# Attention layer with Fourier feed-forward on 8 cores: residual sums and feed-forward as one product of 256 columns, groups 1 and 2 with one set of maxima, and a new order table

## The chip, the cores and the metric

The kernel runs as one program on the 8 NeuronCores of one Trainium2 chip. No core waits for another. The metric is the device time of the slowest core in microseconds (us), and a kernel's time is the median of its runs.

## The reference

`x` holds 4 sequences of 1024 tokens with 128 features, in fp32. Two residual steps are computed:

```python
x = x + attn(layernorm(x))   # 16 heads of 8 dims, rotary, causal softmax, then @ out_w + out_b
x = x + ffn(layernorm(x))    # Re(ifft(fft(x) @ w)) + bias, w complex, 128 x 128
```

Transform, complex matrix and inverse transform are linear, so the feed-forward is one real 128 x 128 matrix. The kernel calls it `mffn` and computes it on the chip from the transform tables `dc`, `dsn`, `dns` and the weights `wr`, `wi`.

## The kernel before

Two cores share a sequence. Each has all 1024 keys (8 tiles of 128) and 512 queries (`NQ`), half the rows of every tile, so that the causal work is equal. The first 20 us load, normalise, project and rotate keys and queries, and cut each fp32 value into three bf16 parts. The 16 heads are worked on in 4 groups of 4 (`HG = 4`).

For each group there are these kinds of work. A letter of `TABLE` stands for each, and the text writes a piece as letter, group and number (S3.9 is the tenth score item of group 3):

- M, "max" (`max_scores`, L715 and L724, and `take_max`, L1145): TensorE multiplies queries by keys into PSUM, and VectorE takes the maximum of each row. There are 9 pieces in a group. They rotate through two places in PSUM (`M_RING = 2`).
- R, "rows" (`cut_max`, `turn_rows`, L734, L1026, L491): when a set of key tiles has all its maxima, GpSimd cuts them into three parts (4 small operations), TensorE transposes them, ScalarE copies them out, and two small DMAs lay them into six rows of `q`. The scores of that set wait for these DMAs.
- S, "scores" (`turned_scores`, L749 and L761, `weights_out`, L1003): the transposed scores with the maximum already subtracted by the product itself, then exp on ScalarE into `pr`. Until the last M they use single banks; after it (`LATE`) an item of two banks is one exp of up to 1024 columns.
- V, "values" (L779): values times weights, fp32, four heads side by side.
- T, "turned outputs" (L788, L1159, L1160): a group's outputs are transposed and divided by the sums of their weights.
- w is a warm-up product, v, k and f belong to projections, parts and the feed-forward matrix.

`TABLE` is one list for all engines. TensorE, VectorE and ScalarE each go through it in that order (`ORDER`), so a piece that waits on one engine holds all behind it on this engine. GpSimd goes through the sets in order (`for g, n in SETS`), and SyncE issues the DMAs in its own fixed order.

`SETS_OF` says which key tiles of a group are one set. Before, every group has two sets, the tiles 0 to 3 (`LOW`) and 4 to 7 (`HIGH`), with one R each. A set of `LOW` has 3 S items, a set of `HIGH` has 7.

After the last group: its outputs are taken in two halves of 256 queries. For each half `turn_last`, normalise, `turn_attention` (L878), copy `aT`, `residual` (L808, the rows `xo` times the identity into PSUM), `project_attention` (L884, `aT` times `wo` added to it), statistics on VectorE (L1187, L1190), root on ScalarE, reciprocal, `yn`, a transpose of it (L902), a copy `ynT` (L1055), the product with `mffn` (L906) and the last addition (L1211). `xo` had the biases added by GpSimd in the main part (L572).

Of the kernel before, what the change touches and what calls it, by code (L numbers as in the profile page):

```python
# [8 lines left out]
ALU = mybir.AluOpType  # L9
# [48 lines left out]
SETS_OF = [[LOW, HIGH], [LOW, HIGH], [HIGH, LOW], [HIGH, LOW]]  # L58
# [75 lines left out]

def half_tiles(half):
    return range(LAST_HALVES[half].start // P, LAST_HALVES[half].stop // P)
# [28 lines left out]
def value_banks(g, n):  # L165
# [11 lines left out]
KINDS = {"M": "max", "R": "rows", "S": "scores", "V": "values", "T": "turned outputs", "v": "project", "k": "select", "f": "feed"}  # L177
COUNTS = {"M": [len(u) for u in UNITS], "R": [len(sets) for sets in SETS_OF], "S": [len(i) for i in SCORE_ITEMS],
          "V": [len(steps) for steps in STEPS_OF], "T": [1] * (HG - 1), "v": [2], "k": [PARTS], "f": [4]}


def _order():
    left = {letter: [(KINDS[letter], g, n) for g, count in enumerate(COUNTS[letter]) for n in range(count)] for letter in KINDS}
    out = []
    for letter in TABLE.replace(" ", ""):
# [5 lines left out]
        if what == "values" and g < HG - 1 and n == len(STEPS_OF[g]) - 1:  # L191
# [8 lines left out]
S_AT = {w: n for n, w in enumerate(x for kind, g, n in ORDER if kind in ("rows", "scores")  # L200
                                   for x in ([(kind, g, n)] if kind == "rows" else [(kind, g, b) for b in SCORE_ITEMS[g][n]]))}
# [11 lines left out]
def _banks():  # L213
# [3 lines left out]
    for at, (what, g, n) in enumerate(ORDER):  # L217
# [10 lines left out]
        elif what in ("rows", "scores"):  # L228
            uses = [(what, g, n)] if what == "rows" else [(what, g, b) for b in SCORE_ITEMS[g][n]]
# [10 lines left out]
    return bank, after, near, far, s_before  # L240


BANK_OF, FREE_AFTER, NEAR, FAR, S_BEFORE_LATE = _banks()
# [5 lines left out]
LAST_WARM = 1, 2, 3  # L249


def build(nc, x_keys, x_own, first_in, sel_in, late_in_, bias_in, rope_in_, identb_in, mask_k, mask_q, ones_in, k_scr, q_scr, out):
    with ExitStack() as ctx:
# [26 lines left out]
        mffn = sb("mffn", [P, D])  # L280
# [31 lines left out]
        yn = sb("yn", [P, QT, D])  # L312
        ynT = sb("ynT", [P, NQ])
# [3 lines left out]
        shift3 = sb("shift3", [P, 2])  # L317
# [13 lines left out]
        SUM_BANK = [NEAR, FAR]  # L331
        TURNED = Y_BANK = [S_BANK[0], S_BANK[1]]
        A_BANK = [NEAR + 1, FAR + 1]
# [57 lines left out]
        own_biased = sem("own_biased")  # L391
        ring_filled = sem("ring_filled")
# [15 lines left out]
        shift3_done = sem("shift3_done")  # L408
        yn0_done = sem("yn0_done")
        yn1_done = sem("yn1_done")  # L410
        y_turned = sem("y_turned")
        ynT_done = sem("ynT_done")
        ffn_done = sem("ffn_done")
# [111 lines left out]
        def _(pool):  # L525
# [17 lines left out]

            steps = [0]
# [21 lines left out]
            for g, n in SETS:  # L566
                cut_max(g, n)
                if (g, n) == (0, 1):
# [7 lines left out]
        def _(pe):  # L576
# [94 lines left out]
            def ffn_transform(i):  # L671
                pe.wait_ge(late_done, 48)
                weights, tables = ((wr, wi), (wi, wr))[i], ((dc, dsn), (dc, dns))[i]
                for j in range(2):
                    mm = pe.matmul(ps[:, fb, i * D:(i + 1) * D], weights[j], tables[j], start=(i == 0 and j == 0), stop=(j == 1),
                                   skip_group_check=True)
                mm.then_inc(ffn_a, 1)
# [6 lines left out]
            def values_bias():  # L684
# [3 lines left out]
                pe.matmul(ps[:, fb, 3 * D:4 * D], bvw[:], wo, start=True, stop=True, skip_group_check=True).then_inc(bias_row, 1)  # L688
# [47 lines left out]
            key_halves = [slice(0, QB), slice(QB, P)]  # L736

# [57 lines left out]
            def turn_last(half):  # L795

                pe.wait_ge(s_read, len(S_AT))
                pe.wait_ge(ring_read, len(RING_AT))
                pe.wait_ge(oraw_last, half + 1)
                for j, at in tiles(half):  # L800
                    mm = pe.transpose(ps[:, TURNED[half], at], oraw[:, (HG - 1) % 2, j * P:(j + 1) * P], ident)
                mm.then_inc(last_turned, 1)

            def residual(half):

                pe.wait_ge(own_biased, 1)
                for j, at in tiles(half):
                    pe.matmul(ps[:, SUM_BANK[half], at], ident, xo[:, j, :], start=(j % 2 == 0), stop=False, skip_group_check=True)  # L808
# [5 lines left out]
            for at, (what, g, n) in enumerate(ORDER):  # L814
# [488 lines left out]
```

## Time and profile before

| | us |
|---|---|
| median of 3 runs | 96.02 (95.93 to 98.18) |
| the profiled execution, time | 96.84 |
| its span, first to last instruction of the slowest core (core 7) | 94.8 |
| spans of the 8 cores | 92.4 to 94.8 |
| busy: TensorE 82.9, VectorE 64.8, ScalarE 62.2, GpSimd 18.4 | |

Span and time are of one execution: 2.0 us of its time lie outside the span. It was 0.8 us longer than the median. A busy TensorE is not TensorE at its peak, since its matmuls overlap and their ends are modelled.

### The profile page before, as it was taken

The numbers are of one execution on the slowest core, as the hardware profiler recorded it, in microseconds if no ns is written. First come the engines' busy times: TensorE is split into PE (matmuls) and PEld (weight loads), VectorE is DVE, ScalarE is ACT, GpSimd is POOL, SyncE is SP. The second block draws the span as 40 slices with busy tenths as digits, with TensorE's granted clock in tenths as the row PEclk, the third lists the DMA queues.
The fourth block names the chain that finished last, engine by engine and source line by source line (L and its number), as shares of the span: only waits on it lengthen the run. The fifth ranks groups of instructions, "written<-read, shape, count | busy, mean of one in ns | idle before, by whom it ended". The sixth has DMA issues, their size and how long they took to land.

```text
span 94.8 us, 3378 instructions; the slowest of 8 cores (92.4 to 94.8 us)
## 1 busy us (share of the span) xinstructions
PE 82.9 (87%) x1439; PEld 45.2 (48%) x1439; DVE 64.8 (68%) x120; ACT 62.2 (66%) x125; POOL 18.4 (19%) x49
## 2 busy tenths in 40 slices
PE   4995999999988992799989899999999999999660
PEld 1312423563356640354555455445556566767240
DVE  3986298999999799377898989998750100214730
ACT  5036846875532740576877986899689999992610
POOL 7960018036300713000300033000320000000000
PEclk9999999999999999958999999999999999999999
DMA  0979996654452332331000000000000000000012
GB/s 21 227 242 280 209 233 189 191 154 118 109 168 76 110 103 70 121 119 67 3 8 8 0 7 1 1 0 7 3 10 0 10 0 7 7 0 0 0 43 68
DMA packets 7259, 7.08 MB, mean 75 GB/s; under 512 B 1410, under 2 KB 5698, under 8 KB 7246
## 3 DMA queue, kind: packets, MB, share of 16 engines
q1 hardware_dynamic: 7246, 6.88, 25.7%
q8 instruction: 11, 0.18, 0.8%
q14 instruction: 2, 0.02, 0.2%
HBM read 4.80 MB, written 2.03 MB: 72 GB/s over the span
## 4 chain that ended last, share of the span: by engine, by line
PE 52%; DMA 17%; ACT 11%; DVE 7%; SPq 6%; issue 3%; DVEq 0%
PE ps L779 18%; PE ps L749 13%; DMA q<-rows_out 8%; ACT pr L1003 6%; PE ps L715 5%; DMA xk<-in_x_keys 5%; DMA q_scr<-qparts 5%; PE ps L761 2%; PE ps L605 2%; PE ps L788 2%; SPq L480 2%; SPq L474 2%; PE ps L906 2%; SPq L484 2%; ACT xn L926 1%
## 5 line engine op out<-in xcount | busy, mean ns | idle before, releaser
L1145 DVE TENSOR_REDUCE negm<-ps 128x2 f32<-128x1024 f32 (+3 forms) x48 | 43.1, 952 | 4.8 <-PE ps L715 2.1
L1003 ACT ACTIVATE pr<-ps 128x512 f32<-128x512 f32 (+2 forms) x66 | 38.2, 637 | 10.6 <-PE ps L749 5.5
L779 PE MATMUL ps<-pr,vpad 128*32 128x256 f32 (+3 forms) x384 | 22.0, 337 | 0.2 <-issue 0.2
L749 PE MATMUL ps<-q,kb 51*64 51x256 bf16 (+7 forms) x384 | 15.7, 255 | 4.1 <-DMA q<-rows_out 2.4
L715 PE MATMUL ps<-kb,q 64*64 64x512 bf16 (+3 forms) x200 | 15.9, 341 | 0.5 <-DVE negm L1145 0.4
L749 PEld LDWEIGHTS ps<-q,kb 51*64 51x64 bf16 (+1 forms) x384 | 8.8, 107 | 10.7 <-issue 3.6
L779 PEld LDWEIGHTS ps<-pr,vpad 128*32 128x32 f32 x384 | 9.4, 110 | 6.1 <-issue 1.8
L1159 DVE RECIPROCAL rden<-ps 128x16 f32<-128x16 f32 (+1 forms) x5 | 1.2, 238 | 14.2 <-PE ps L788 12.0
L581 PE MATMUL ps<-warm 128*128 128x512 bf16 x26 | 9.4, 481 | 1.3 <-DVE warm L1082 1.2
L715 PEld LDWEIGHTS ps<-kb,q 64*64 64x64 bf16 x200 | 5.8, 108 | 8.7 <-issue 6.0
L561 POOL CAST mcut<-negm 128x8 bf16<-128x8 f32 x8 | 1.5, 189 | 39.2 <-DVE negm L1153 31.4
L724 PE MATMUL ps<-mk,mq 64*64 64x128 bf16 x128 | 6.6, 225 | 0.0
L761 PE MATMUL ps<-mq,mk 64*64 64x128 bf16 (+1 forms) x160 | 6.5, 207 | 0.0
L581 PEld LDWEIGHTS ps<-warm 128*128 128x128 bf16 x26 | 2.7, 114 | 5.7 <-issue 2.5
L539 POOL TENSOR_TENSOR krest<-kprod,kparts 128x256 f32<-128x256 f32 x4 | 2.6, 669 | 11.5 <-ACT kparts L941 11.5
L601 PE MATMUL ps<-xnT,first 128*128 128x512 f32 x8 | 4.1, 618 | 0.0
L724 PEld LDWEIGHTS ps<-mk,mq 64*64 64x64 bf16 x128 | 4.0, 112 | 0.0
L761 PEld LDWEIGHTS ps<-mq,mk 64*64 64x64 bf16 x160 | 3.8, 107 | 0.1
L626 PE MATMUL ps<-kparts,sel 128*64 128x512 bf16 x24 | 3.6, 389 | 0.0
L951 ACT ACTIVATE kb<-ps,first 115x512 bf16<-115x512 f32 x4 | 2.5, 682 | 0.8 <-PE ps L626 0.8
L1084 DVE MEMSET kb<- 128x3072 f32 x1 | 2.6, 2618 | 0.6 <-issue 0.6
L919 ACT ACTIVATE rstd<-mv,eps 128x4 f32<-128x4 f32 x2 | 0.6, 290 | 3.5 <-DVE mv L1074 3.5
(94 smaller groups left out, 93.0 us busy)
## 6 DMA issues: line engine op xcount, KB each, us to landing
kb<-k_scr SPq DMA_DIRECT2D x12, 96.0 KB
rope<-in_rope SPq DMA_DIRECT2D x2, 512.0 KB, 6.9
k_scr<-kparts SPq DMA_DIRECT2D x2, 288.0 KB, 3.7
q<-q_scr SPq DMA_DIRECT2D x6, 96.0 KB
xk<-in_x_keys SPq DMA_DIRECT2D x2, 256.0 KB, 3.8
late<-in_late SPq DMA_DIRECT2D x1, 384.0 KB, 5.1
k_scr<-kparts SPq DMA_DIRECT2D x2, 192.0 KB, 2.9
q_scr<-qparts SPq DMA_DIRECT2D x1, 288.0 KB, 3.1
```

The lines of the kernel that those rows point to most:

```text
L539: pool.tensor_tensor(krest[:, half, c], kprod[:, half, 0, c], kparts[:, half, 0, c], ALU.subtract).then_inc(k_rested, 1)
L581: pe.matmul(ps[:, bank, :], warm[:, 0:P], warm[:], start=True, stop=True)
L601: pe.matmul(ps[:, K_BANK[half][j], :], wq[:, 2 + j, :], xnT[:, half * HALF:(half + 1) * HALF], start=True, stop=True).then_inc(k_projected, 1)
L626: mm = pe.matmul(ps[r * HALF_ROWS:(r + 1) * HALF_ROWS, SEL_K_BANK[j], :], sel[:, 1, a, 2 * r + j, SEL_COLUMNS[r]], kparts[:, half, a, :], ...
L715: mm = pe.matmul(ps[j * QB:(j + 1) * QB, bank + r, at:at + n], q[HALF_AT[r], 2 * g + j, x * QB:(x + 1) * QB], kb[HALF_AT[r], c // HALF, 2 ...
L724: mm = pe.matmul(ps[j * QB:(j + 1) * QB, bank + r, at:at + P], mq[mask_rows(r), 0:QB], mk[mask_rows(r), :], start=False, stop=True, skip_g ...
L749: mm = pe.matmul(ps[keys, bank, col:col + q1 - q0], kb[at, kt // HT, 2 * g + j, k0:k0 + QB], q[at, 2 * g + j, q0:q1], start=(col == 0), st ...
L761: mm = pe.matmul(blocks[:, two[0]:two[-1] + 1:max(two[-1] - two[0], 1), :], mk[at, keys], mq[at, 0:len(two) * QB], start=False, stop=True, ...
L779: mm = pe.matmul(ps[VC * e:VC * (e + 1), bank, q0:q1], vpad[:, kt, g * HPG + e, :], pr[:, EXP_AT[g, n] % P_RING, at:at + q1 - q0], start=( ...
L1003: act.activation(pr[:, at:at + len(banks), columns], ps[:, bank:bank + len(banks), columns], ACT.Exp, scale=SCALE).then_inc(s_read, len(ba ...
L1084: dve.memset(kb[:, :, 2:, :].bitcast(F32), 0.0).then_inc(kb_zeroed, 1)
L1145: ins = dve.tensor_reduce(negm[:, g, int(k0 > 0), :, x:x + 1], ps[:, bank:bank + 2, col:col + keys], AX_X, ALU.max, negate=True)
```

## The change

1. The last part. With `centred`, a copy of `dc` whose first row is zero, `mffn` removes the mean by itself, so for a sum s (input, attention and biases) the result is s + bf + (s times `mffn`) / deviation. The own rows are transposed once in the main part (new piece O, `turn_own`, copy `xoT`). `residual` multiplies them by `wide_in` = [identity, `mffn`], and `project_attention` multiplies `aT` by `wide_out` = [`wo`, `wo` times `mffn`], both 256 columns into one bank. Then statistics, root, reciprocal and one multiply-add per tile give the result. `yn`, its transposes, `ynT` and the last product are gone.
2. New constants: GpSimd makes `centred` and the identity and `wo` halves of the wide operands ahead of its first `cut_max`; TensorE transposes `wo` and multiplies it by `mffn`, ScalarE copies both.
3. GpSimd adds the biases to `xo` after the first `cut_max` instead of after the second. The bias row now also waits for ScalarE's copy of the new product.
4. Groups 1 and 2 have one set of all 8 tiles, with one R, 9 S and 9 V instead of 10 each.
5. `turn_last(0)` becomes a piece L of the table, ahead of S3.9. `turn_attention(0)` and `residual(0)` come ahead of the last V. The load of ScalarE's table for the root comes behind the copy of `aT` of the first half. One warm-up product instead of six remains in the last part.
6. `TABLE` is new.

```diff
-SETS_OF = [[LOW, HIGH], [LOW, HIGH], [HIGH, LOW], [HIGH, LOW]]
+SETS_OF = [[LOW, HIGH], [ALL], [ALL], [HIGH, LOW]]
+OWN_BIASED_AFTER = (0, 0)
 TABLE = (
-    "M Mvk Mkk Mw MwR Mv M Mff MfSf MS MRw MSVw MV MSw MSV MS MSVR MSV MSV MSVR MS MSV MSVV MS MSV MSVVS "
-    "MVR MSV MS MVS MSV MSV MSVV MRS MVSVTRS MVSSSSVVVRSS SVVTVVSSSVVV VSSSVVSTVVVV")
+    "M Mv Mkkk M MwwR Mv M Mff MfS MfS MR MV MSV MOV MSww MS MSV MS MVS MVwRS MVS MV MVV MSw MS MSVS MVS "
+    "M MSVwR MSV MSV MSV MSV MSVVS MTSVR MSSVSSSVVVVR SSSVVTVSSSVV VSSVSVVVTLSV VV")
-LAST_WARM = 1, 2, 3
+LAST_WARM = 1
...
+            pool.wait_ge(late_done, 48)
+            pool.tensor_copy(centred[:], dc).then_inc(constants_done, 1)
+            pool.tensor_copy(wide_in[:, 0, :], ident).then_inc(constants_done, 1)
+            pool.tensor_copy(wide_out[:, 0, :], wo).then_inc(constants_done, 1)
+            pool.wait_ge(constants_done, 3)
+            pool.memset(centred[0:1, :], 0.0).then_inc(constants_done, 1)
...
             for g, n in SETS:
                 cut_max(g, n)
-                if (g, n) == (0, 1):
+                if (g, n) == OWN_BIASED_AFTER:
                     pool.wait_ge(xo_in, 16)
                     pool.wait_ge(bias_ready, 1)
...
+                pe.matmul(ps[:, fb, 0:D], woT[:], mffn, start=True, stop=True, skip_group_check=True)
+                pe.matmul(ps[:, fb, D:2 * D], bvw[:], wo, start=True, stop=True, skip_group_check=True).then_inc(bias_row, 1)
...
+            def turn_own():
+                bank = free_bank(("own", 0, 0))
+                pe.wait_ge(own_biased, 1)
+                for j in range(QT):
+                    mm = pe.transpose(ps[:, bank, j * P:(j + 1) * P], xo[:, j, :], ident)
+                mm.then_inc(s_filled, 1)
...
+                    if (g, n) == (HG - 1, len(STEPS_OF[HG - 1]) - 1):
+                        turn_attention(0)
+                        residual(0)
                     values(g, n)
...
+            turned_out(0)
+            bring_table(ACT.Sqrt)
+            last_out(1)
+            turned_out(1)
...
                 elif what == "feed" and n == 3:
-                    dve.wait_ge(bias_row, 1)
-                    dve.tensor_tensor(bo, bo, ps[:, FFN_BANK, 3 * D:4 * D], ALU.add).then_inc(bias_ready, 1)
+                    dve.wait_ge(w_product_out, 1)
+                    dve.tensor_tensor(bo, bo, ps[:, FFN_BANK, D:2 * D], ALU.add).then_inc(bias_ready, 1)
...
+                dve.tensor_tensor(sums_biased[:, last_tiles(half), :], sums(half)[:, :, 0, :],
+                                  bf.rearrange("p (o d) -> p o d", o=1).to_broadcast([P, 2, D]), ALU.add)
...
+                for t in half_tiles(half):
+                    ins = dve.scalar_tensor_tensor(out=xo[:, t, :], in0=sums(half)[:, t % 2, 1, :], scalar=rs3[:, t:t + 1],
+                                                   in1=sums_biased[:, t, :], op0=ALU.mult, op1=ALU.add)
+                ins.then_inc(result_done, 1)
+            last_normalize(1)
+            last_stats(0)
+            last_result(0)
+            last_stats(1)
+            last_result(1)
```

## Rows read from the trace of the kernel before

**Rows 1.** Spans and mean granted TensorE clock, of two cores.

```profile
core 2: 93.4 us, clock 1.000
core 7: 94.8 us, clock 0.980
```

**Rows 2.** Busy time by stretch, core 7: length, TensorE, weight loads, VectorE, ScalarE, GpSimd, clock.

```profile
38.40:70.40 32.00, 30.38 (x726) 16.25 (x726) 27.44 (x34) 25.91 (x54) 3.13 (x16) 0.95 0.08 25
70.40:82.70 12.30, 12.07 (x337) 8.17 (x328) 0.90 (x4) 11.95 (x16) 0.78 (x4) 1.00 0.02 3
82.70:92.60 9.90, 7.82 (x74) 5.32 (x66) 4.53 (x20) 4.91 (x13) 0.00 (x0) 1.00 0.05 14
```

**Rows 3.** Timeline of VectorE, core 7: start, us, operation [idle before it, releaser].

```profile
31.03 0.17 DVE L1153 TENSOR_TENSOR negm<-negm 128x8 f32<-128x8 f32 x1
31.58 0.29 DVE L1170 TENSOR_TENSOR biases<-biases,ps 128x128 f32<-128x128 f32 x1 [0.38 <-PE ps L688]
...
41.27 2.42 DVE L1145 TENSOR_REDUCE negm<-ps 128x2 f32<-128x1024 f32 x3 [0.56 <-PE ps L724]
44.26 1.23 DVE L1145 TENSOR_REDUCE negm<-ps 128x2 f32<-128x1024 f32 x1 [0.56 <-PE ps L724]
...
69.13 1.23 DVE L1145 TENSOR_REDUCE negm<-ps 128x2 f32<-128x1024 f32 x1 [0.30 <-PE ps L724]
```

**Rows 4.** Timeline of GpSimd, core 7.

```profile
24.00 0.19 POOL L561 CAST mcut<-negm 128x8 bf16<-128x8 f32 x1 [1.02 <-DVE negm L1145]
...
31.26 0.19 POOL L561 CAST mcut<-negm 128x8 bf16<-128x8 f32 x1 [6.25 <-DVE negm L1153]
...
32.23 1.27 POOL L572 TENSOR_TENSOR xo<-xo,biases 128x512 f32<-128x512 f32 x1
```

**Rows 5.** The chain that ended last, in order of time: start, us, what.

```profile
27.43 3.14 DMA q<-rows_out
...
33.67 4.65 DMA q<-rows_out
```

**Rows 6.** Timeline of TensorE, core 7, in the main part.

```profile
38.36 0.41 PE L749 MATMUL ps<-q,kb 64*64 64x256 bf16 x8 [2.19 <-DMA q<-rows_out]
...
68.63 0.39 PE L715 MATMUL ps<-kb,q 64*64 64x512 bf16 x4
...
82.21 1.29 PE L779 MATMUL ps<-pr,vpad 128*32 128x128 f32 x32
...
83.80 0.43 PE L779 MATMUL ps<-pr,vpad 128*32 128x128 f32 x8
```

**Rows 7.** Busy time of one stretch, core 2; columns as in rows 2.

```profile
38.40:41.00 2.60, 2.05 (x52) 1.08 (x49) 2.36 (x2) 2.40 (x6) 0.00 (x0) 1.00 0.33 106
```

**Rows 8.** The same stretch on core 7.

```profile
38.40:41.00 2.60, 2.48 (x37) 0.96 (x41) 1.23 (x1) 2.10 (x4) 0.00 (x0) 0.79 0.35 113
```

**Rows 9.** Timeline of ScalarE, core 7.

```profile
76.84 5.87 ACT L1003 ACTIVATE pr<-ps 128x1024 f32<-128x1024 f32 x7
82.76 0.37 ACT L1034 COPY oraw<-ps 128x256 f32<-128x256 f32 x1
83.15 1.28 ACT L914 ACT_TABLE_LOAD   x1
84.44 0.20 ACT L914 ACTIVATE table_probe<-vpad 128x1 f32<-128x1 f32 x1
```

**Rows 10.** The chain that ended last: fp32 products, and the last part.

```profile
10.25 0.87 PE ps L601 x2
...
84.87 0.45 PE ps L808 x4
...
86.68 0.51 DVE st L1187 x2
...
92.11 0.42 DVE xo L1211
```

**Rows 11.** Groups of instructions with their shapes: count, busy us, mean ns, idle before.

```profile
L1107 DVE SCALAR_TENSOR_TENSOR ps<-ps,first,rope 128x512 f32<-128x512 f32 x2 | 1.5, 754 | 1.9 <-PE ps L601 1.9
```

More of the change, by code:

```diff
@@ L227, in _banks @@
             ring += 1
-        elif what in ("rows", "scores"):
-            uses = [(what, g, n)] if what == "rows" else [(what, g, b) for b in SCORE_ITEMS[g][n]]
+        elif what == "last":
+            bank[what, g, n], after[what, g, n] = slots.pop(0)
+        elif what in ("rows", "own", "scores"):
+            uses = [(what, g, n)] if what != "scores" else [(what, g, b) for b in SCORE_ITEMS[g][n]]
             if at < LATE_FROM:
@@ L239, in _banks @@
                 slots.append((first, ("s", s)))
-    return bank, after, near, far, s_before
-BANK_OF, FREE_AFTER, NEAR, FAR, S_BEFORE_LATE = _banks()
+    for n, (first, free) in enumerate(slots):
+        bank["tail", 0, n], after["tail", 0, n] = first, free
+    return bank, after, s_before
+BANK_OF, FREE_AFTER, S_BEFORE_LATE = _banks()
 FIRST = 6 * D + 6
@@ L330, in build @@
         LAST_PV = [PV_BANK, S_BANK[2]]
[L331 to L333 removed]
+        TURNED = [BANK_OF["last", 0, 0], BANK_OF["tail", 0, 0]]
+        A_BANK = [bank + 1 for bank in TURNED]
+        SUM_BANK = [PV_BANK, BANK_OF["tail", 0, 1]]
         x_in = [sem("x_in0"), sem("x_in1")]
@@ L795, in turn_last, with turn_attention @@
             def turn_last(half):
[L797 to L798 removed]
+                bank = free_bank(("tail", 0, 0) if half else ("last", 0, 0))
                 pe.wait_ge(oraw_last, half + 1)
                 for j, at in tiles(half):
[L801 removed]
+                    mm = pe.transpose(ps[:, bank, at], oraw[:, (HG - 1) % 2, j * P:(j + 1) * P], ident)
                 mm.then_inc(last_turned, 1)
             def residual(half):
[L806 removed]
+                if half == 0:
+                    pe.wait_ge(s_read, S_AT["own", 0, 0] + 1)
+                else:
+                    free_bank(("tail", 0, 1))
+                for j, _ in tiles(half):
+                    pe.matmul(ps[:, SUM_BANK[half], j % 2 * 2 * D:(j % 2 + 1) * 2 * D], xoT[:, j * P:(j + 1) * P],
+                              wide_in[:].rearrange("p w d -> p (w d)"), start=(j % 2 == 0), stop=False, skip_group_check=True)
+            def turn_attention(half):
+                pe.wait_ge(attn_done, half + 1)
                 for j, at in tiles(half):
[L808 removed]
+                    mm = pe.transpose(ps[:, A_BANK[half], at], attn[:, j, :], ident)
+                mm.then_inc(a_turned, 1)
             pe.wait_ge(zeroed, 2)
@@ L1174, in _ @@
                     normalize(g, BANK_OF[what, g, n], range(QT)).then_inc(ring_read, 1)
-            def sums(half):
-                return ps[:, SUM_BANK[half], 0:2 * P].rearrange("p (j d) -> p j d", d=D)
-            for half in range(2):
-                dve.wait_ge(last_turned, half + 1)
-                normalize(HG - 1, TURNED[half], half_tiles(half)).then_inc(attn_done, 1)
+                elif what == "last":
+                    last_normalize(0)
             def last_stats(half):
```

124 lines of the change are left out of this document (51 added, 73 removed).

## The prediction

> **What bounds the kernel now.** I read the spans of the cores first: the slowest core lost some TensorE clock and the core at full clock is 1.4 us shorter [rows 1]. So I follow the slowest core, and keep in mind that part of its time is clock.
>
> Then the busy time by stretch [rows 2] and the timelines of the engines, to see who waits for whom. Three stages matter.
>
> From 38.4 to 70.4 us VectorE takes maxima. It works 27.4 of 32.0 us, TensorE 30.4, ScalarE 25.9. A maximum of full width takes 1.23 us and they follow each other [rows 3], so VectorE sets the pace wherever TensorE delivers in time. Where it does not, a row of the timeline has idle time before it.
>
> From 70.4 to 82.7 us TensorE (12.07) and ScalarE (11.95 of 12.3) are both full: the scores and values that were left over when the last maximum was taken. ScalarE needs 5.87 us for five full and two half exps, 0.98 us for a full one [rows 9].
>
> From 82.7 us a chain of small steps crosses the engines and ends with the addition at 92.53 [rows 10]; 2.3 us later the output has landed and the span ends.
>
> **The change, part by part.** I take its stages in order of time, each against the profiled execution.
>
> *Constants on GpSimd.* Three copies of 128 columns and a small fill come ahead of the first cut. The addition of 512 columns took 1.27 us, so 0.3 us each is my estimate, 1.0 us in all. GpSimd idled 1.02 us right there [rows 4]. A remainder of 0.1 us would delay the first rows DMA only if SyncE were ready, but that one stood behind other issues until 27.43 [rows 5]. I take 0, at most 0.3.
>
> *Bias row and second cut.* This is the wait that the change adds. Before, the second cut started at 31.26, just after the joining of the maxima at 31.03 to 31.20 [rows 3, 4]. After the change GpSimd first waits for `bias_ready` and adds `xo`, and only then cuts. `bias_ready` now needs, in order: the new copy and product for `wo`, ScalarE's two exps of S0.0, its copy of the product (about 32.6), and VectorE, which takes M1.0 first (31.6 to 32.85) and then the bias row (0.29). That is 33.2, where before it was 31.87 [rows 3]. Then 1.27 us of addition, and the cut, whose four operations took the 0.97 us from 31.26 to the start of the addition [rows 4]: 35.5 instead of 32.2.
>
> Who is behind it: TensorE waits in R0.1 with M1.2 queued behind. Its own work ends near 32.9, so it stands still for about 2.7 us, and VectorE, done with M1.1 at 34.4, for 1.7 us. The rows DMA starts at 36.2 instead of 33.67. Before it took 4.65 us, behind loads still under way, and the first one 3.14 [rows 5]; the later start meets less of them. It lands at 39.3 to 40.9. Before TensorE got going at 38.36 after waiting 2.19 us [rows 6]. But the new table puts more ahead of the waiting S0.3 (M1.5, O, V0.2), so that the old stall shrinks to 0 to 1.5 us. M1.2 to M1.5 then run on VectorE from 36.1 to 41.15. M1.6, which started at 41.27 before [rows 3], starts at 41.15 if nothing else comes, and at 42.5 if TensorE falls to its lower clock after the wait. That it may is shown by core 7: after its wait the granted clock was 0.79 for 2.6 us, a mixture of 2.4 and 1.2 GHz, with 37 matmuls; core 2 at full clock did 52 [rows 7, 8]. I take 41.85: **+0.6 us** (-0.1 to +1.3).
>
> *Maxima from M1.6 to M3.8.* Same maxima, same widths. VectorE idled six times from 44.26 to 69.13, 2.28 us in all (the first and the last of them stand in the rows) [rows 3]. The 0.56 us at 44.26 come from the lower clock and go. Of the other 1.72 us I expect 0.4 back: single sets save one score item and one rows piece per group, 0.3 to 0.6 us of TensorE each, but the table places 13 score items between M2.5 and M3.7 as before, and 2.1 us of TensorE work behind M3.6 and 2.0 us behind M3.7 where a maximum lasts 1.23. So **-0.95 us** (-2.3 to 0). M3.8, issued at 68.63 before [rows 6], moves to 68.3.
>
> *What is left at M3.8.* Counted from the two tables: before, S2.6 to S2.9 are left of group 2, two of them half items, 3.0 full exps (256, 512, 512 and 256 columns per bank). After, S2.4 to S2.8, five full ones. Group 3 is the same in both. Two more exps are 1.96 us of ScalarE; before, S2.5 was still in its queue at M3.8 and took 1.0 us of this stage, now the queue is nearly empty. So the end of S3.8's exp, 82.1 before (82.71 less 0.6 for S3.9's half exp [rows 9]), comes **+1.0 us** later relative to M3.8 (+0.5 to +1.9). TensorE has 256 columns more of values and about as little room.
>
> *The last part, counted from the end of S3.8's exp.* Before, the statistics of the first half start at +4.6 and the last addition ends at +10.4 [rows 9, 10]. After:
>
> - ScalarE copies `oraw` (0.37 [rows 9]) to +0.4. TensorE can transpose only then, and S3.9 comes behind it (L takes a bank pair out of the rotation, so S3.9 also needs the pair of S3.8). L and S3.9 end at +1.1.
> - V3.7 and V3.8 to +2.2 (V3.6 to V3.8 took 1.29 [rows 6]), `turn_attention(0)` to +2.5.
> - `residual(0)`: 0.45 us for two tiles of 128 columns before [rows 10]. fp32 columns cost the same in a wide product: 0.87 us for one of 512 [rows 10]. So 0.86, to +3.2, and V3.9 behind it (0.43 [rows 6]) to +3.65.
> - ScalarE: copy `aT` to +3.0, table load 1.28 us and probe as in rows 9, so the copy of the second half, ready at +3.65, starts at +4.4 and ends at +4.75. Before it started at +2.45.
> - `turn_last(1)`, `residual(1)` 0.86 and `project_attention(0)` 0.86 follow each other in TensorE's queue: +6.8. That is 2.2 us later than before.
> - VectorE: statistics and variances 0.78, the new addition 0.43 (the width of the old one [rows 10]; it covers ScalarE's root), reciprocal 0.2, two multiply-adds. For these, 754 ns at 512 columns [rows 11] gives 0.35 each, since 1.04 ns a column leaves 0.2 fixed. All twice: 4.1 us, where before 5.85 us were needed. A gain of 1.75 us.
>
> Together the end is at +10.9 against +10.4: **+0.5 us** (-0.6 if L and S3.9 find more room and V3.9 less, +1.2). The five warm products taken out cost nothing while TensorE keeps its clock. The new constants' products (0.5 us of TensorE) lie in the stall of the second cut.
>
> *Two rules of the Trainium skill, beside the sum.* For the wide product: "Larger matmuls are more efficient than smaller matmuls, when possible" (Perfetto Trace Analysis, Optimizing Tensor Performance, Matmuls). The trace has 0.44 us per 256 fp32 columns either way; by the rule the end would come up to 0.8 us earlier, and the trace decides against it. For the table load: the page ScalarE: Activation LUTs, What ACT_TABLE_LOAD costs, has a drain of 1.38 us behind the 1.28 us of the load. Here it would stand in the path of the second half, and the time would be 98.6.
>
> **Sum.** +0.6 - 0.95 + 1.0 + 0.5 = +1.15 us: span 95.95, time of that execution 98.0. Against the median of 96.02: **97.2 us**.
>
> **The rivals.**
>
> *Slower, by the second cut.* The wait for `bias_ready` puts TensorE on its lower clock on every core and the rows land late. M1.6 starts at 42.5 (+1.3), and the six idle times give back nothing but the 0.56: +1.3 - 0.56 + 1.0 + 0.5 = +2.25, 98.3 us. It decides as soon as TensorE waits longer in R0.1 than core 7 did at 38.36 (2.19 us). For it: the chain above has no slack on VectorE. Against it: O and M1.5 are ahead of the DMA wait.
>
> *Faster, by the last part.* If TensorE reaches `project_attention(0)` no later than before, the 1.75 us stand alone: -0.35 + 1.0 - 1.75 = -1.1, 94.9 us. It needs the wide products beside waits. Against it: the table load and three wide products in one queue.
>
> *Faster, by that and the maxima.* If the idle times of VectorE also vanish (-2.28 instead of -0.95): 93.6 us. For it: several places of the new table have no work behind a maximum.
>
> *The table switch drains.* In the trace the probe runs 0.01 us after the load [rows 9], so no drain is seen. If ScalarE did wait 1.4 us there, 98.6 us.
>
> **How the numbers follow.** Chances: forecast 0.43, slower by the cut 0.24, faster by the last part 0.15, faster by both 0.15, drain 0.03. The forecast's own range is 96.0 to 98.0. The range over all is 94.0 to 98.8: it leaves out half of the fastest case and the worst ends of the sum. About 2%, 1.9 us, is what a measurement of this kernel can tell from no change. Below 94.1 lies the fastest case and a little: 0.17. Above 97.9 lie the two slower cases, of which a part stays below: 0.25. Within: 0.58.
>
> **What would show it.** A row of TensorE at R0.1 with over 2 us idle before it; GpSimd's second cut at about 34.5; M1.6 at about 41.9; fewer and shorter idle times of VectorE before M3.8; ScalarE's full exps from M3.8 on two more; the table load before the second copy of `oraw`; statistics of the first half 6.8 us after S3.8's exp and 4.1 us from there to the end. I am wrong if GpSimd cuts the second set before 33 us, or if the statistics start under 5.5 us after that exp.

## The result and the profile of the changed kernel

The changed kernel is slower: 98.97 us in the median of four runs (98.57 to 100.06), against 95.97 (95.66 to 98.18) for the kernel before on the same chip. The ratio is 1.031, with an interval of 1.025 to 1.037. The forecast was 97.2, the range 94.0 to 98.8. A comparison uses undisturbed executions alone, which is why a ratio can differ a little from the quotient of two medians.

The profiled execution of the changed kernel took 98.75 us, that of the kernel before 96.84. The first was 0.2 us below its kernel's median, the second 0.8 above it. So the profiles can show 1.9 us of a loss of 3.0.

Read first the spans and clocks of the cores. This view shows core, span, mean granted TensorE clock:

```profile
core 0: 96.4 us, clock 0.963
core 3: 95.2 us, clock 0.979
core 6: 96.6 us, clock 0.963
core 7: 95.1 us, clock 0.975
```

Before, cores at full clock were among them and were the shorter ones [rows 1]. Now no core is above 0.981, and the shortest of the eight spans is 95.1 us. The page says where the clock is lost; this is its line of 40 slices, 2.4 us each:

```profile
PEclk9999999999999975589999999999999999999999
```

The dip is around 34 to 44 us. Between 36 and 41 us the granted clock was 0.50 to 0.68 on all eight cores; before, four cores had 0.72 to 0.89 there and four had 1.00. A value of 0.50 is the lower level, 1.2 of 2.4 GHz, all the time. That stretch on core 6, columns as in rows 2:

```profile
36.00:41.00 5.00, 5.00 (x72) 2.64 (x68) 3.67 (x4) 0.79 (x3) 0.00 (x0) 0.50 0.17 48
```

TensorE is busy in all 5.00 us, but with 72 matmuls only, and VectorE in 3.67 of 5.00. Here a full TensorE row beside an idle VectorE is a slow clock, not much work.

What set it off starts on GpSimd. Its timeline on core 6, to be held against [rows 4]:

```profile
22.91 0.30 POOL L558 COPY centred<-late 128x128 f32<-128x128 f32 x1
...
23.74 0.20 POOL L563 MEMSET centred<- 1x128 f32 x1
23.89 0.18 POOL L582 CAST mcut<-negm 128x8 bf16<-128x8 f32 x1
...
32.98 1.26 POOL L593 TENSOR_TENSOR xo<-xo,biases 128x512 f32<-128x512 f32 x1 [8.09 <-DVE biases L1209]
34.18 0.19 POOL L582 CAST mcut<-negm 128x8 bf16<-128x8 f32 x1
```

The constants come ahead of the first cut and cost nothing: it starts at 23.89, before at 24.00. The second cut starts at 34.18 where it started at 31.26, since GpSimd now first waits for the bias row and adds it to `xo`. TensorE on core 6:

```profile
33.35 0.41 PE L740 MATMUL ps<-kb,q 64*64 64x512 bf16 x4 [0.92 <-DMA kb<-k_scr]
...
35.25 0.28 PE L759 MATMUL ps<-identb,mcut 128*24 128x128 bf16 x1 [1.43 <-POOL mcut L585]
35.46 0.64 PE L740 MATMUL ps<-kb,q 64*64 64x512 bf16 x4
36.03 1.08 PE L811 MATMUL ps<-pr,vpad 128*32 128x256 f32 x8
```

TensorE waits twice: 0.92 us in M1.1 for the second half of the keys, then 1.43 us in R0.1 for the cut. Eight matmuls lie between. From R0.1 on the clock is low: four products of 512 columns take 0.64 us at 35.46, where they took 0.41 at 33.35, and eight value products take 1.08 us. Core 0, whose clock between 36 and 41 us was 0.50 as well, had only the wait for the cut:

```profile
34.96 0.28 PE L759 MATMUL ps<-identb,mcut 128*24 128x128 bf16 x1 [2.27 <-POOL mcut L585]
```

On the eight cores the wait in R0.1 was 1.43 to 2.53 us; three of them had waited 0.20 to 0.92 us for the keys before it. VectorE on core 6, against [rows 3]:

```profile
31.03 0.17 DVE L1185 TENSOR_TENSOR negm<-negm 128x8 f32<-128x8 f32 x1
...
32.56 0.28 DVE L1209 TENSOR_TENSOR biases<-biases,ps 128x128 f32<-128x128 f32 x1
33.87 1.23 DVE L1177 TENSOR_REDUCE negm<-ps 128x2 f32<-128x1024 f32 x1 [1.04 <-PE ps L749]
36.15 1.23 DVE L1177 TENSOR_REDUCE negm<-ps 128x2 f32<-128x1024 f32 x1 [1.05 <-PE ps L740]
37.95 1.29 DVE L1177 TENSOR_REDUCE negm<-ps 128x2 f32<-128x768 f32 x2 [0.57 <-PE ps L749]
39.84 1.23 DVE L1177 TENSOR_REDUCE negm<-ps 128x2 f32<-128x1024 f32 x1 [0.61 <-PE ps L740]
42.05 4.84 DVE L1177 TENSOR_REDUCE negm<-ps 128x2 f32<-128x512 f32 x6 [0.97 <-PE ps L749]
46.92 0.17 DVE L1185 TENSOR_TENSOR negm<-negm 128x8 f32<-128x8 f32 x1
...
69.66 1.23 DVE L1177 TENSOR_REDUCE negm<-ps 128x2 f32<-128x1024 f32 x1 [0.25 <-PE ps L749]
```

Five idle times follow each other. The first is the wait for keys, the second the wait for the cut, and the other three (2.15 us together) are the low clock. The row of 42.05 holds six maxima; M1.5 is the first two of them (512 columns each, 1.29 us), so M1.6 starts at 43.3, where it was 41.27. The two small joining operations are a good ruler for all that follows: from 31.03 to 46.92 are 15.89 us, before 14.49 on core 7. On the eight cores the ruler reads 14.6 to 15.9 now and 12.2 to 14.5 before.

This is not peculiar to the profiled execution. In the four executions of the changed kernel 8, 7, 7 and 7 of the eight cores have a mean clock below 0.985 (a mark that only serves to count the cores). In the 55 executions of the kernel before that stand beside the experiments it is never more than four cores, and none or one in 39 of them.

The last part of core 6: the end of the full exps, the table load and both copies of `oraw` on ScalarE (against [rows 9]), then pieces of the chain that ended last (against [rows 10]).

```profile
78.32 5.19 ACT L1043 ACTIVATE pr<-ps 128x1024 f32<-128x1024 f32 x6
83.33 0.45 ACT L1028 COPY oraw<-ps 128x256 f32<-128x256 f32 x1
...
86.42 1.28 ACT L941 ACT_TABLE_LOAD   x1
87.72 0.20 ACT L941 ACTIVATE table_probe<-vpad 128x1 f32<-128x1 f32 x1
87.83 0.35 ACT L1028 COPY oraw<-ps 128x256 f32<-128x256 f32 x1
```

```profile
88.32 0.41 PE ps L833 x2
88.73 0.86 PE ps L843 x4
89.60 0.88 PE ps L926 x4
90.50 0.51 DVE st L1220 x2
...
93.50 0.17 DVE rs L1231
```

S3.8's exp ends at 83.4, the statistics of the first half start at 90.50, and the last multiply-add ends at 94.31, 10.9 us after that exp. The wide products of `residual(1)` and `project_attention(0)` took 0.86 and 0.88 us and stand one behind the other, with the statistics right behind them.

### The profile page after: what moved, and what is told of

Same layout as the page of the kernel before. It is cut to its first block and busy times, and to the rows that moved or that the text cites. A ratio compares the mean times of both kernels' runs of the same rounds, so it can differ in the third digit from the quotient of the medians.

```text
span 96.6 us, 3184 instructions; the slowest of 8 cores (95.1 to 96.6 us)
## 1 busy us (share of the span) xinstructions
PE 82.7 (86%) x1353; PEld 43.5 (45%) x1353; DVE 64.9 (67%) x121; ACT 60.6 (63%) x117; POOL 17.7 (18%) x45
## 5 line engine op out<-in xcount | busy, mean ns | idle before, releaser
L1043 ACT ACTIVATE pr<-ps 128x512 f32<-128x512 f32 (+2 forms) x61 | 37.4, 676 | 7.9 <-PE ps L793 4.9
L781 PE MATMUL ps<-q,kb 64*64 64x256 bf16 (+15 forms) x320 | 14.7, 268 | 1.1 <-ACT pr L1043 0.9
L1191 DVE RECIPROCAL rden<-ps 128x16 f32<-128x16 f32 (+1 forms) x5 | 1.2, 236 | 16.3 <-PE ps L820 12.3
L781 PEld LDWEIGHTS ps<-q,kb 64*64 64x64 bf16 (+1 forms) x320 | 7.2, 107 | 8.3 <-ACT pr L1043 4.2
L602 PE MATMUL ps<-warm 128*128 128x512 bf16 x21 | 7.2, 461 | 1.9 <-DVE warm L1114 1.2
L793 PE MATMUL ps<-mq,mk 64*64 64x128 bf16 (+1 forms) x152 | 7.5, 211 | 0.0
L582 POOL CAST mcut<-negm 128x8 bf16<-128x8 f32 (+1 forms) x6 | 1.1, 190 | 32.6 <-DVE negm L1185 29.9
L602 PEld LDWEIGHTS ps<-warm 128*128 128x128 bf16 x21 | 1.9, 112 | 5.6 <-issue 1.7
L1066 ACT COPY rows_out<-ps 24x128 bf16<-24x128 bf16 (+1 forms) x6 | 1.5, 254 | 2.8 <-PE ps L759 2.8
```

The source lines that it names most:

```text
L602: pe.matmul(ps[:, bank, :], warm[:, 0:P], warm[:], start=True, stop=True)
L781: mm = pe.matmul(ps[keys, bank, col:col + q1 - q0], kb[at, kt // HT, 2 * g + j, k0:k0 + QB], q[at, 2 * g + j, q0:q1], start=(col == 0), st ...
L793: mm = pe.matmul(blocks[:, two[0]:two[-1] + 1:max(two[-1] - two[0], 1), :], mk[at, keys], mq[at, 0:len(two) * QB], start=False, stop=True, ...
L1043: act.activation(pr[:, at:at + len(banks), columns], ps[:, bank:bank + len(banks), columns], ACT.Exp, scale=SCALE).then_inc(s_read, len(ba ...
```

## The experiments

All ratios are to the kernel before on the same chip, each with its 95% interval. The kernel before had medians of 96.87, 96.46 and 95.97 us in the three series. Times of one kernel on different chips aren't compared, ratios are.

**The cut first.** The change with one number different: the bias is added behind the second cut, as before.

```diff
-OWN_BIASED_AFTER = (0, 0)
+OWN_BIASED_AFTER = (0, 1)
```

> The changed kernel with one thing put back: GpSimd makes the second cut before it adds the biases to the own rows. Theory A (the late second cut makes TensorE wait and puts it on its lower clock, and this is most of the 3 us): the second cut starts near 31.5 instead of 34.2, the rows DMA near 33.7 instead of 35.8, M1.5 starts 1.5 to 2 us earlier than 42.05, the time falls from 99.0 to 97.0 to 97.5. Rival B (the last part and the work left at the last maximum cost the time): the time stays within 0.4 us of 99.0.

Measured: 97.24 us in the median of 10, ratio 1.001 (0.995 to 1.007). The granted clock from 36 to 41 us was 1.00 on all cores, and the ruler read 11.1 to 12.6 us. The first row below is the stretch on core 0, the other two VectorE there; eleven maxima of 9.34 us follow each other without a gap.

```profile
36.00:41.00 5.00, 4.77 (x114) 2.69 (x114) 5.00 (x7) 2.93 (x7) 0.00 (x0) 1.00 0.30 95
```

```profile
34.67 9.34 DVE L1177 TENSOR_REDUCE negm<-ps 128x2 f32<-128x1024 f32 x11 [0.67 <-PE ps L749]
44.04 0.17 DVE L1185 TENSOR_TENSOR negm<-negm 128x8 f32<-128x8 f32 x1
```

It follows that the order of two steps on GpSimd is all of the 3%. In the time, everything else of the change adds up to nothing.

One thing blurs this and some later runs. The time of an execution less its longest span is 1.8 to 2.2 us in every execution of the kernel before and 2.2 to 2.6 in the changed kernel, but 2.9 to 3.7 us in six of the ten executions here (and 3.0 to 3.4 in four of ten of the run with near keys below). In the executions that the ratio uses, the longest span is 93.8 us in the median, against 94.35 for the kernel before, a ratio of 0.994. So within the span the rest of the change may be a small gain. No run shows where the time outside the span comes from.

**The bias first, in the kernel before.** The same step moved in the other direction, on the old sets and table.

```diff
-                if (g, n) == (0, 1):
+                if (g, n) == (0, 0):
```

> The kernel before with one thing changed: GpSimd adds the biases ahead of its second cut. Theory A: the cut starts near 33.2 instead of 31.3, TensorE waits for it in R0.1 with M1.0 and M1.1 done, and waits again for the rows DMA; more cores show the lower clock; the time rises by 1 to 2 us over 96.0. Rival B: the old table has room there, under 0.4 us.

Measured: 97.58 us in the median of 4, ratio 1.012 (1.003 to 1.021). The late cut costs here too, but about a third of what it costs in the change. So its price depends on what stands around it. The profiled execution does not show where the price lies. R0.1 waited 1.54 us on every core, but the wait for the second rows, 0.62 to 2.19 us before, was gone or short (at most 0.18 us). The ruler read 12.3 to 13.8 us, no more than the 12.2 to 14.5 of the kernel before. Three of eight cores had a clock of 0.73 to 0.75 between 36 and 41 us, where the kernel before had four with 0.72 to 0.89. Over all four executions, though, 3 to 5 cores have a mean clock below 0.985, more than in most executions of the kernel before. That the clock is the cause in this kernel is likely, not shown.

**The last part alone.** The kernel before with the new last part and its constants, the cut first, on old sets. L is put ahead of the last V of its word and O behind the V of its own; `turn_attention(0)` and `residual(0)` come behind the last V, not ahead of it.

```diff
-    "... MfSf MS MRw MSVw MV MSw MSV MS ... VSSSVVSTVVVV")
+    "... MfSf MS MRw MSVw MV MSw MSVO MS ... VSSSVVSTVVVLV")
```

> The last part of the change alone (one product of 256 columns, own rows turned once, constants) on the old sets and an old table with O behind S0.3 and L ahead of the last V; the biases after the second cut, turn_attention(0) and residual(0) behind the last V. Theory A (the last part is worth about nothing, since wide products and the table load take what the transposes give): statistics of the first half start 2 us later counted from S3.8's exp, 4.1 us from there to the end instead of 5.85, time 96.2 to 97.0. Rival C (the last part is a gain and the sets and the table are the loss): 94.5 to 95.3.

Measured: 98.19 us in the median of 4, ratio 1.018 (1.009 to 1.027). It had a wait that I had not foreseen. VectorE on core 0, then TensorE in the last part of core 0:

```profile
32.94 0.29 DVE L1209 TENSOR_TENSOR biases<-biases,ps 128x128 f32<-128x128 f32 x1 [1.40 <-ACT wide_out L1016]
```

```profile
87.41 0.41 PE L833 MATMUL ps<-first,oraw 128*128 128x128 f32 x2 [1.46 <-ACT oraw L1028]
```

The bias row stood ahead of M1.0 on VectorE and needed a copy that ScalarE makes behind the exps of S0.0, so the maxima stood still for 1.40 us. This is my placing, not the change's. The second row is the change's own: TensorE waits 1.46 us for the copy of the second half of `oraw`, which on ScalarE stands behind the copy of `aT` and the table load. With both in it, the 1.8% are not the price of the last part alone.

**The sets alone.** The kernel before with one set for groups 1 and 2, and the new table less O and L.

```diff
-SETS_OF = [[LOW, HIGH], [LOW, HIGH], [HIGH, LOW], [HIGH, LOW]]
+SETS_OF = [[LOW, HIGH], [ALL], [ALL], [HIGH, LOW]]
```

> The sets and the new table alone (O and L taken out), with the last part, constants and cut of the kernel before. Theory A: without the late cut TensorE keeps its clock on most cores, five full exps are left at the last maximum, the time is 96.3 to 97.3. Rival C (sets and table are the loss): 98 or more.

Measured: 96.91 us in the median of 10, ratio 0.997 (0.991 to 1.003): no difference that can be told. Seven cores kept full clock and read 11.2 to 12.3 on the ruler; core 6 had a clock of 0.60 and 13.9. What stood ahead of that was a wait of 1.13 us for the first rows at 31.88; from 33 to 36 us its clock was 0.53. Cores 0 and 4 waited 0.90 and 0.81 us for the same rows and kept 1.00.

**Work in the wait.** The change as it is, cut still late, with six idle products of 512 columns ahead of R0.1, to tell the lower clock from the waiting.

```diff
-    "... M Mff MfS MfS MR MV ..."
+    "... M Mff MfS MfS MwwwwwwR MV ..."
```

> The changed kernel with its late second cut, and six warm-up products of 512 columns put ahead of R0.1, where TensorE waits for the cut. The wait stays (the cut still ends near 35.2); only what TensorE does in it changes. Theory A1 (most of the loss is the lower clock that follows the idle time): the granted clock from 36 to 41 us is 1.00 on most cores, M1.5 starts near 41 instead of 42, the time falls to 97.3 to 98.0. Theory A2 (the wait itself is the loss): at most 0.4 us under 99.0, or slower.

Measured: 98.20 us in the median of 5, ratio 1.026 (1.017 to 1.034), not distinguishable from the change's 1.031. The profiled execution took 100.14 us. In it seven cores had full clock from 36 to 41 us and a ruler of 13.2 to 13.8. Core 1 had not, and was the longest, 96.8 us. TensorE on core 1:

```profile
34.70 0.64 PE L740 MATMUL ps<-kb,q 64*64 64x512 bf16 x4 [2.09 <-DMA kb<-k_scr]
...
35.38 2.74 PE L868 MATMUL ps<-warm 128*128 128x512 bf16 x6
38.05 0.23 PE L759 MATMUL ps<-identb,mcut 128*24 128x128 bf16 x1
```

There the wait for keys, which stands ahead of the idle products, took 2.09 us by itself. The products then ran at the low clock, 0.46 us each, and made R0.1 later still. Cores 3, 5 and 7 waited 0.60, 0.43 and 1.01 us for the keys and kept full clock.

The ratio alone does not decide, but the spans do. In the other four executions no core has a mean clock below 0.985, and the longest spans are 94.4 to 95.0 us, against 96.0 to 97.8 in the change. R0.1 on the seven cores ran at 35.2 to 36.2 us, as late as in the change (34.95 to 36.26). On cores 0, 2 and 3 VectorE then worked all 5.00 us from 36 to 41: the three idle times of the changed kernel are gone, so they were the clock. On core 3 the ruler reads 13.2 us against 15.9 on core 6 of the change, which prices the low clock at 2.7 us there. What holds the time up is outside the span: 3.2 to 4.1 us in all five executions. Measured by longest spans, in the executions that the ratio uses, this run stands at 94.5 against 93.3 us for the kernel before, 1.013, where its time has 1.026.

**The near keys.** The cut first, and group 1's units in the order that asks for the near half of the keys first.

```diff
 UNITS = [UNITS_OF[tuple(sets)] for sets in SETS_OF]
+UNITS[1] = UNITS_OF[(LOW, HIGH)]
```

> The changed kernel with the second cut first, and the maxima of group 1 in the order that the two sets had, so that M1.1 and M1.2 need only the first half of the keys and M1.3 is the first to need the second. In the changed kernel M1.1 waited 0.92 us for the second half. Theory: that wait goes from TensorE, R0.1 comes 0.5 to 0.9 us earlier, the time falls by 0.3 to 0.8 us against the same kernel without it (ratio 1.001). Rival: the wait only moves to the rows DMA of S0.3, 0 to 0.2 us.

Measured: 95.86 us in the median of 10, ratio 0.999 (0.994 to 1.005). The ruler read 11.17 us on six cores, 11.33 and 11.67 on the others, about the bare length of the nine units' maxima. Against the cut first alone the time is the same within the intervals.

**The late cut with near keys**, as in the change otherwise, so that the only wait left is that for the cut.

```diff
 OWN_BIASED_AFTER = (0, 0)
...
+UNITS[1] = UNITS_OF[(LOW, HIGH)]
```

> The changed kernel with its late second cut kept, and only the maxima of group 1 in the order that needs the near half of the keys first. It separates the two waits that the trace of the changed kernel shows ahead of R0.1: M1.1 for the keys (0.92 us) and R0.1 for the cut (1.43 us). If the cut alone sets the loss: the stretch between the joinings of groups 0 and 1, 14.6 to 15.9 us in the changed kernel, keeps its length within 0.5 us, and so does the time (about 98.5). If the wait for the keys is half of it: 97.5 or less.

Measured: 99.07 us in the median of 4, ratio 1.034 (1.025 to 1.043). The wait for keys was not what made the late cut dear. TensorE on core 2, and its stretch:

```profile
36.13 0.23 PE L760 MATMUL ps<-identb,mcut 128*24 128x128 bf16 x1 [2.47 <-POOL mcut L586]
36.69 0.84 PE L812 MATMUL ps<-pr,vpad 128*32 128x256 f32 x8
```

```profile
36.00:41.00 5.00, 4.87 (x69) 2.49 (x69) 3.46 (x4) 1.08 (x4) 0.08 (x1) 0.66 0.13 35
```

One wait of 2.47 us has taken the place of 0.92 and 1.43, and the clock falls as before (0.66 to 0.71 on six cores). But two cores kept 1.00, and they had the same wait of 2.47 us. Cores 0 and 2, and the stretch on core 0:

```profile
core 0: 93.6 us, clock 0.992
core 2: 96.1 us, clock 0.977
```

```profile
36.00:41.00 5.00, 4.86 (x98) 2.44 (x94) 5.00 (x6) 2.97 (x7) 0.00 (x0) 1.00 0.18 54
```

All eight cores waited 2.46 or 2.47 us in R0.1. The ruler reads 13.07 us on the two that kept their clock and 14.5 to 15.2 on the six that lost it; the spans are 93.6 and 93.8 us against 95.2 to 96.1. Cores 2 and 3, the longest, had also waited 0.63 and 0.49 us for the first rows; the other four had spans of 95.2 and 95.3. So in one execution, with one wait, the low clock is worth 1.4 to 1.7 us of span. What kept the clock on two cores stays open.

**The same with work in the wait**: eight idle products ahead of R0.1.

```diff
-    "... M Mff MfS MfS MR MV ..."
+    "... M Mff MfS MfS MwwwwwwwwR MV ..."
```

> The same with eight warm-up products ahead of R0.1, so that TensorE is busy for 1.7 of the about 2.3 us that it waits for the cut. Against the run without them, only the clock changes. If the lower clock costs 1 to 2 us in the slowest core: the stretch between the joinings falls to 12.8 to 13.5 us on all cores and the time to 96.5 to 97.3. If the waiting itself is the loss: no faster than the run without them.

Measured: 96.92 us in the median of 4, ratio 1.013 (1.005 to 1.022). All eight cores had 1.00 from 36 to 41 us. TensorE on core 3, and its stretch:

```profile
33.61 1.90 PE L869 MATMUL ps<-warm 128*128 128x512 bf16 x8
35.97 0.23 PE L760 MATMUL ps<-identb,mcut 128*24 128x128 bf16 x1 [0.46 <-POOL mcut L586]
36.53 0.64 PE L812 MATMUL ps<-pr,vpad 128*32 128x256 f32 x8
```

```profile
36.00:41.00 5.00, 5.00 (x96) 2.57 (x99) 4.35 (x5) 2.37 (x6) 0.00 (x0) 1.00 0.16 47
```

R0.1 came no earlier than in the run before: at 35.23 us on core 1 in both, here at 35.97 on core 3, there at 35.70. On core 1, which had kept its clock there too, the ruler is 13.07 in the one and 13.08 in the other, so the idle products themselves cost nothing. The value products behind R0.1 took 0.64 us instead of 0.84 on core 2 there and 1.08 in the change. This is the run that splits the price. Of the 3.4% between the late and the early cut with near keys (1.034 and 0.999), 2.1% are the lower clock (1.034 less 1.013) and 1.4% the waiting itself (1.013 less 0.999). Each of the two is uncertain by about 1%. The 1.4 to 1.7 us between the cores of the run before agree with the 2.1% within that.

| ratio to the kernel before | order of the change | near keys |
|---|---|---|
| cut late | 1.031 | 1.034 |
| cut late, work in the wait | 1.026 | 1.013 |
| cut first | 1.001 | 0.999 |

**Another order of the last part**, with the cut first. ScalarE loads the table before any copy of the second half; TensorE takes `residual(0)` behind the last value product and `residual(1)` behind `turn_attention(1)`, so that only one wide product stands between `turn_last(1)` and the statistics. The idle product at the end goes.

```diff
-                        residual(0)
...
+            residual(0)
             turn_last(1)
-            residual(1)
             project_attention(0)
             turn_attention(1)
-            keep_warm(LAST_WARM, LAST_PV[1])
+            residual(1)
             project_attention(1)
```

> The changed kernel with the second cut first (as in the first experiment) and the last part in another order: ScalarE loads its table right behind S3.9's exp; TensorE does turn_attention(0), the last V, residual(0), turn_last(1), project_attention(0), turn_attention(1), residual(1), project_attention(1), with no warm-up product. Theory (the wide products cost 0.86 us each in the path and the table load holds the second half): statistics of the first half start about 4.9 us after S3.8's exp instead of 7.0, the end comes 1.5 to 2 us earlier, 94.6 to 95.4 where the kernel before has 96.0. Rival (the path of the last part is set by VectorE's own steps): under 0.5 us.

Measured: 94.31 us in the median of 6, ratio 0.989 (0.983 to 0.995). Against the cut first alone that is 1.2%; with near keys on both sides, the next run against 0.999, it is 1.9%. On core 5 the end came 9.4 us after the exp of S3.8, in the changed kernel 10.9. The run moved several steps at once and took the idle product out. It follows that the loss in the last part was the order of the two queues, ScalarE's and TensorE's, and not the wide product; which of the moved steps gave it is not separated.

**All three: cut first, near keys, the other order.** The diff of the last run and these two lines:

```diff
-OWN_BIASED_AFTER = (0, 0)
+OWN_BIASED_AFTER = (0, 1)
+UNITS[1] = UNITS_OF[(LOW, HIGH)]
```

> All three: second cut first, last part in the other order, group 1 with its near keys first. If the effects add: 94.2 to 95.0 where the kernel before has 96.0.

Measured: 93.51 us in the median of 6 (93.05 to 93.86), ratio 0.980 (0.975 to 0.984). This is the fastest version of the study, 2.0% ahead of the kernel before and some 5% ahead of the change. The last part of core 0, ScalarE and then VectorE:

```profile
81.61 1.28 ACT L941 ACT_TABLE_LOAD   x1
...
83.26 0.38 ACT L1028 COPY oraw<-ps 128x256 f32<-128x256 f32 x1
```

```profile
85.09 0.49 DVE L1220 BATCH_NORM_STATS2 st<-ps 128x6 f32<-128x128 f32 x2 [0.40 <-PE ps L926]
...
88.38 0.61 DVE L1233 SCALAR_TENSOR_TENSOR xo<-ps,rs,sums_biased 128x128 f32<-128x128 f32 x2
```

**Old sets with the new last part in its better order**, the cut first and the bias row behind M1.0, which takes away the wait of my third run.

```diff
-    "... M Mff MfSf MS MRw ..."
+    "... M Mff MfS MfS MRw ..."
```

> The last part of the change in the better order on the old two sets and an old table, the bias row behind M1.0 on VectorE and the second cut first. It tells what the one set and the new table are worth beside the last part. In the third experiment VectorE waited 1.40 us for the bias row with M1.0 behind it; that goes, and the order of the last part gave about 1.8 us elsewhere. If sets and table are worth nothing: 94.0 to 94.8 (as the sixth run, ratio 0.989). If they are worth 1 to 2 us: 95.5 to 96.3.

Measured: 96.00 us in the median of 10, ratio 1.001 (0.996 to 1.006). With the new sets and table the same last part had 0.989 and, with near keys, 0.980. So these are worth 1.2 to 2.1% once the cut is early, each uncertain by about 0.8%. In the run of the sets alone I saw nothing of it. TensorE on core 7 shows one thing that the old table keeps, the wait for the second rows:

```profile
37.70 0.41 PE L781 MATMUL ps<-q,kb 64*64 64x256 bf16 x8 [1.45 <-DMA q<-rows_out]
```

**L behind S3.9**, in the fastest version.

```diff
-    "... VSSVSVVVTLSV VV")
+    "... VSSVSVVVTSLV VV")
```

> The fastest kernel so far (second cut first, last part in the other order, near keys first) with L behind S3.9 instead of ahead of it, so that ScalarE makes the exp of S3.9 without the 0.97 us idle time between the copy and that exp. If this idle time is on the path: 0.3 to 0.7 us faster, ratio about 0.974. If TensorE's values cover it: within 0.2 us of the eighth run.

Measured: 94.55 us in the median of 10, ratio 0.989 (0.984 to 0.994). I expected it to be faster, and it was slower than the 0.980 of the fastest version. TensorE on core 0:

```profile
81.71 0.41 PE L834 MATMUL ps<-first,oraw 128*128 128x128 f32 x2 [1.13 <-ACT oraw L1028]
```

The copy of the first half follows the table's order on ScalarE too. It came at 81.20, behind the exp of S3.9, and at 79.57 in the fastest version. The last multiply-adds start at 89.32 against 88.38.

## Why the prediction was wrong, step by step

The sign and most steps held. The forecast for the profiled execution was 98.0 us against 98.75 measured; the time was 0.2 us beyond the range.

**The step that failed** is the term of M1.6: "I take 41.85: **+0.6 us** (-0.1 to +1.3)". Measured, M1.6 starts at 43.3, so the term is +2.05 us, beyond its upper end. The rival for the slower side named the mechanism, a lower clock on every core after the wait, and gave it 0.24. It was what happened, on all eight cores. Its bound of +1.3 was too small because the price of the low clock was. The prediction put it at 1.35 us, M1.6 at 42.5 instead of 41.15. With work in the wait and full clock, core 3 reaches M1.6 at about 40.6 (the ruler's end there, 44.21, less the 3.6 us that it takes from M1.6), so on core 6 the low clock cost 2.7. Two readings stand behind this:

- I took core 7 before as the measure of the lower clock, 0.79 for 2.6 us [rows 8]. There it was one short stretch, after which one maximum waited (0.56 us at 44.26 [rows 3]). After the change the clock is 0.50 for five microseconds on core 6, and M1.3, M1.4 and M1.5 each wait for TensorE (0.57, 0.61 and 0.97 us).
- I had M1.1 behind M1.0 without a wait. The new unit order of group 1 asks for the second half of the keys in its second unit, and on core 6 this one waited for their DMA; VectorE lost 1.04 us. I had read the sets of the diff and not the units that come with them. This was a misreading without a price: core 0 had no such wait, waited for the cut instead, and reads the same 15.89 us on the ruler; with near keys and a late cut the ratio stays at 1.034.

I had also put against this rival that "O and M1.5 are ahead of the DMA wait". That held, and it was no help: the wait for rows was gone, but the clock had fallen in the wait for the cut. The condition that I set, a wait of more than 2.19 us in R0.1, was met on five cores (2.27 to 2.53 us) and not on core 6 (1.43 us; with the wait for keys 2.35, and eight matmuls between). As a test it was too sharp: two cores kept their clock after 2.47 us in another run, and one lost it after 1.13. The split by the two late runs then gives what the clock was worth: about 2.1% of 3.4%.

The Trainium skill, in TensorE: Matmul & The Clock Gate (HAM oscillation — how this bites in real kernels), has a case in which waits between short bursts of matmuls put the engine back on its lower clock, so that each next burst starts slow. Six of the eight cores of the late cut with near keys agree: 2.47 us of waiting, then 0.66 to 0.71. The other two waited as long and kept 1.00.

**The other steps**, with the measured value behind each:

- Constants on GpSimd, taken as 0: right; three copies of 0.30 us and a fill, and a cut at 23.89.
- Second cut at 35.5 done: measured 34.18 to 35.2. `bias_ready` was forecast for 33.2 and the bias row ended at 32.84. The rows DMA starts at 35.84 against 36.2. The delay was sized rightly; what TensorE does after such a delay was not.
- Maxima from M1.6 to M3.8, -0.95 (-2.3 to 0): measured -1.5. They took 26.3 us (43.3 to 69.66) against 27.86, with 1.19 us of idle time on VectorE against 2.28 before. So 1.1 of the 1.5 us are idle time, close to the 0.95 that I took; the other 0.4 I had not foreseen.
- Left at M3.8, +1.0 (+0.5 to +1.9): measured +0.8. M3.8 is 0.53 us later than before, and the exp of S3.8 ends 1.3 us later (83.4 against 82.1).
- The last part, +0.5: measured +0.5, the end at +10.9 after that exp as forecast. The statistics start at +7.1 (forecast +6.8), and from there it is 3.81 us (forecast 4.1). Two sums in its working are a little off, 2.5 and 0.86 make 3.36 and not 3.2, and VectorE's terms taken twice make 4.2 and not 4.1; neither moves the end by more than 0.1 us. The wide products took 0.86 and 0.88 us, twice the 0.45 us of half the columns [rows 10], so for these products the trace does not bear out the sentence on larger matmuls that the prediction quotes from the Trainium skill (Perfetto Trace Analysis, Optimizing Tensor Performance, Matmuls).
- The rival of a draining table switch: no. The probe starts at 87.72, 0.02 us after the load.
- The rival of a faster last part: not in the change. But it is real once the order is another: 9.4 us instead of 10.9. I had its obstacle right, "the table load and three wide products in one queue", and counted it as given.

The terms now sum to 2.05 - 1.5 + 0.8 + 0.5 = +1.85 us, and the profiled executions differ by 1.91.

**The second error** is in how the sum was carried to the median. I took 98.0 less the 0.8 us by which the profiled execution before stood above its median. The changed kernel's profiled execution stands 0.2 us below its own. With 0.75 us from the terms this makes up the 1.8 us between 97.2 and 98.97. Why the 0.8 did not carry over is argued, not shown: before, the slowest core had lost clock in that execution and others had not [rows 1], and from execution to execution none to four cores lose it; after, seven or eight of eight lose it in each of the four executions, so the slowest core always has.

What stays open: why the sets alone showed no gain in the kernel before, while they are worth 1.2 to 2.1% beside the new last part. The low clock that one core had there, behind the wait for the first rows, would hide a part of it; no run took it out of that kernel. Open too are what decides which core loses its clock after equal waits, and where the additional 1 us and more outside the span comes from in some executions.

## What to carry to other kernels

Before an operation is put ahead of another on a lightly loaded engine, ask which engine waits for the second one and what clock it will have afterwards: a delay of 2.9 us on GpSimd cost 3%, and about two of these three came from TensorE running slowly in the five microseconds behind the wait, not from the wait. When a sum of small terms comes out near the edge and one rival is a change of clock, take its price for all cores and for as long as the queue is behind, for the slowest of eight cores sets the time. If the delay is unavoidable, idle products in the wait keep the clock up, if it has not fallen before they begin, and the waiting itself remains (1.4% here); better is to move the step back, which was one number here.

## What the runs showed of the hardware

- TensorE dropped to its lower level after a single wait of 2.27 us on one core and 2.47 on others, and after 0.92 and 1.43 us with eight matmuls between. In one execution all eight cores had the wait of 2.47 us: six lost the clock, two kept it. So an equal wait does not decide it alone. The same eight value products took 0.64 us at full clock and 1.08 at the low one, and VectorE's maxima, which do not depend on that clock, then idled 0.57 to 0.97 us each on core 6.
- Idle products kept the clock where it was still up when they began (eight in 1.90 us, 0.24 each, on all eight cores) and lengthened the queue where it wasn't (six in 2.74 us, 0.46 each, on one core).
- With the late cut, seven or eight of eight cores had a mean clock below 0.985 in each execution of the change, six or seven with near keys, and three to five in the kernel before. With the cut first or with idle products in the wait it was none to two.
